# Two-layer convolution on one core: the first layer-1 tiles of an image are normalised one step later

**Trace summary.** The page is one execution under the profiler, slowest core; times in us unless marked ns, Lnnn a source line. Parts: engine busy times, 40 slices in busy tenths (PEclk is TensorE's granted clock), DMA queues, the critical chain, the costliest instruction groups (busy, mean ns, idle before and its releaser), DMA issues.

```text
span 4459.3 us, 187881 instructions
## 1 busy us (share of the span) xinstructions
PE 4202.4 (94%) x77504; PEld 2044.7 (46%) x77504; DVE 4129.9 (93%) x8952; ACT 2838.0 (64%) x4719; POOL 2431.0 (55%) x2052
## 2 busy tenths in 40 slices
PE   3889999999999999999999999999999999999996
PEld 2434444444444444444444444444444444444442
DVE  7999999999999989899999998899999999999972
ACT  3556666666666656666666666666666666666654
POOL 2545555555555555555555555555555555555552
PEclk9999999999999999999999999999999999999999
DMA  6668889899898988889899998988999889987866
GB/s 191 161 146 228 237 232 245 233 243 243 234 245 235 253 220 231 236 232 248 238 247 239 243 241 217 245 234 232 247 237 251 238 235 247 237 230 203 220 171 177
DMA packets 350630, 1017.42 MB, mean 228 GB/s; under 512 B 74576, under 2 KB 93264, under 8 KB 349776
## 3 DMA queue, kind: packets, MB, share of 16 engines
q1 hardware_dynamic: 349776, 1005.33, 85.2%
HBM read 257.41 MB, written 134.22 MB: 88 GB/s over the span
## 4 chain that ended last, share of the span: by engine, by line
PE 70%; DVE 20%; issue 6%; DMA 1%; ACT 1%; SPq 1%; POOL 1%; DVEq 0%; ACTq 0%; POOLq 0%
PE p_l L894 18%; PE p_v L894 18%; PE p_dil L904 16%; PE p_pool L914 12%; PE p_w L885 3%; PE p_misc L865 3%; DVE image L586 2%; DVE beats L526 2%; DVE bst L405 2%; DVE rw L619 2%; DVE p_v L613 1%; DVE image L602 1%; DVE rw L625 1%; DMA seams<-norm 1%; DVE diff L547 1%
## 5 line engine op out<-in xcount | busy, mean ns | idle before, releaser
L796 POOL TENSOR_TENSOR norm<-scaled,norm 128x512 f16<-128x512 f32 x1024 | 1142.6, 1116 | 1373.2 <-ACT norm L717 1373.2
L754 ACT ACTIVATE rw<-p_w 128x512 f32<-128x512 f32 x1024 | 555.5, 594 | 1365.2 <-PE p_pool L885 1360.7
L894 PE MATMUL p_l<-norm,w_l 128*32 128x512 f16 x9216 | 1093.2, 380 | 40.1 <-DVE image L602 22.0
L894 PE MATMUL p_v<-seams,w_v 128*32 128x512 f16 x9216 | 1119.4, 386 | 4.6 <-issue 4.5
L894 PE MATMUL p_v<-norm,w_v 128*32 128x512 f16 x9216 | 1118.6, 387 | 0.5 <-issue 0.5
L894 PE MATMUL p_l<-seams,w_l 128*32 128x512 f16 x9216 | 1095.2, 380 | 1.6 <-issue 1.6
L904 PE MATMUL p_dil<-dil_wins,w_v 128*32 128x512 f16 x18432 | 1090.7, 378 | 4.5 <-issue 4.4
L803 POOL TENSOR_TENSOR base<-base,rw 128x512 f32<-128x512 f32 x512 | 655.7, 1281 | 544.1 <-DVE rw L619 543.3
L707 ACT ACTIVATE scaled<-image,coef 128x512 f32<-128x512 f32 x1024 | 838.4, 819 | 114.9 <-POOL norm L796 69.7
L717 ACT ACTIVATE norm<-image,coef 128x512 f16<-128x512 f32 x1024 | 832.9, 813 | 3.2 <-DMA seams<-norm 3.2
L914 PE MATMUL p_pool<-norm,w_pool 128*32 128x512 f16 x6144 | 757.5, 380 | 16.0 <-ACT rw L754 13.0
(11 more groups left out here) (92 smaller groups left out, 5805.0 us busy)
## 6 DMA issues: line engine op xcount, KB each, us to landing
seams<-norm SPq DMA_DIRECT2D x832, 325.0 KB, 5.6
dil_wins<-norm SPq DMA_DIRECT2D x1856, 130.0 KB, 3.6
image<-in_x SPq DMA_DIRECT2D x256, 512.0 KB, 5.7
out_y<-image SPq DMA_DIRECT2D x256, 512.0 KB, 4.1
xs<-in_x SPq DMA_DIRECT2D x468, 256.0 KB, 6.3
seams<-norm SPq DMA_DIRECT2D x192, 260.0 KB, 4.5
dil_wins<-norm SPq DMA_DIRECT2D x192, 97.5 KB, 2.9
seams<-norm SPq DMA_DIRECT2D x192, 65.0 KB, 4.3
```

The source lines that it names most:

```text
L754: nc.scalar.activation(rw[m][:], spread_bank(m)[:], ACT.Copy, scale=UNSCALE[m]).then_inc(rw_ready, 1)
L796: nc.gpsimd.tensor_tensor(dst[:, :, LO, :], scaled[layer][:], dst[:, :, HI, :], ALU.subtract).then_inc(lo_ready[layer], 1)
L894: last = mm(dst[b * C:b * C + C, :, :], weights[:, kw, wp, tap * C:tap * C + C], rows, start=m == 0, stop=m == len(todo) - 1)
```

**Old kernel.**

| what | value |
|---|---|
| median of 3 executions | 4460.93 us (4456.98 to 4466.43) |
| profiled execution: its time, its span | 4461.04 us, 4459.3 us |
| TensorE matmul busy | 4202.4 us, 94% |
| VectorE busy | 4129.9 us, 93% |
| ScalarE busy | 2838.0 us, 64% |
| GpSimd busy | 2431.0 us, 55% |
| mean granted TensorE clock | 0.992 |

**Computes.**

```python
def layer0(x):                       # xn = group_norm(x)
    g = mean(xn, axis=(2, 3)); h = relu(g @ gw1.T + gb1)
    logits = (h @ gw2.T + gb2)[:, :, None, None] + einsum('bchw,nc->bnhw', xn, sw) + sb
    w = softmax(logits); w = top-2 of 4 kept, divided by their sum      # per pixel
    return (xn * w[0] + conv3x3(xn, k1, kb1) * w[1]
            + conv3x3(xn, k2, kb2, dilation=2) * w[2] + avgpool3x3(xn) * w[3])
x = x + layer0(x)
x = x + conv3x3(group_norm(x), weight, bias)
```

**Patch.** In the step with the image's event no layer-1 tile is split any more (two were, at its end). In the step behind it four are: in the first half one directly behind the operator weights (`early`) and one at the end of the half; in the second half again one directly behind the weights and the row of weights for the next step, and one at the end. GpSimd's low parts follow the same order.

```diff
+        def tile_of(s, tile):
+            return s - LAG + SPLIT1 + tile // TU, tile % TU
+
-        def split1_tiles(s, t):
-            if not has(s - LAG + SPLIT1):
+        def split1_tiles(s, t, early):
+            if not has(s - LAG + SPLIT1) or out0_event(s) is not None:
                 return ()
-            if out0_event(s) is None:
-                return (t,)
-            return ((), range(TU))[t]
+            if out0_event(s - 1) is not None:
+                return ((-TU, 1 - TU), (0, 1))[t][0 if early else 1:][:1]
+            return () if early else (t,)
...
-            def split1(s, t):
-                for tile in split1_tiles(s, t):
-                    split_tile(1, s - LAG + SPLIT1, tile)
+            def split1(s, t, early):
+                for tile in split1_tiles(s, t, early):
+                    split_tile(1, *tile_of(s, tile))
...
                     if t == 1 and has(s + 1) and out0_event(s) is None:
                         weights_row(s + 1)
+                    split1(s, t, True)
                     if has(s + SPLIT0):
                         split_tile(0, s + SPLIT0, t)
...
-                    split1(s, t)
+                    split1(s, t, False)
...
             def step(s):
                 for t in range(TU):
+                    for tile in split1_tiles(s, t, True):
+                        low_part(1, *tile_of(s, tile))
                     if has(s + SPLIT0):
                         low_part(0, s + SPLIT0, t)
                     if has(s):
                         add_weighted(s * TU + t)
-                    for tile in split1_tiles(s, t):
-                        low_part(1, s - LAG + SPLIT1, tile)
+                    for tile in split1_tiles(s, t, False):
+                        low_part(1, *tile_of(s, tile))
```

**Forecast.** TensorE was taken to be busy nearly all the time in the steady stretch, with VectorE close behind. Of 19.9 us of waits 11 us were credited: 4460.9 - 11 = 4450 us, range 4438 to 4463.

**Effect.** Run time went up by 0.6%.

| what | before | after |
|---|---|---|
| median of the executions | 4462.56 us (4) | 4490.73 us (4483.11 to 4491.31, 4) |
| ratio | 1 | 1.006, 95% interval 1.0043 to 1.0078 |
| profiled execution: span | 4459.3 us | 4489.5 us |
| VectorE, ScalarE, GpSimd busy | 4129.9, 2838.0, 2431.0 us | 4104.8, 2837.5, 2427.8 us |

The kernel is 0.6% slower, 28 us, where 0.25% faster was forecast.

What follows compares the result with a forecast made beforehand.

Steps and rivals of the forecast that it cites:

- The wait on ScalarE goes: Step ending an image's layer-0 statistics: weights come about 3 us earlier, so TensorE's 14 waits, 19.9 us in all, should go.
- ScalarE had room for the two splits: Step receiving the two moved splits: ScalarE's work is about 16 us in a step of 16.6, so it just fits.
- What that is worth in its own step: At the 14 waits: VectorE becomes the limit soon after, so about half is credited, 19.9 x 0.55 = 11 us.
- It adds nothing: Whole change: no cost, it only moves two splits into a step where ScalarE had room after the weights.
- The way to the other side that was named: Following step: later seam copies and late ScalarE cost TensorE 2 us more per image than saved, about 4480; slower 0.11.
- The queue seems able to bear it: First seam copy: the tile it waits for comes 1 to 2.5 us later, which the queue seems able to bear.

**Why the prediction was wrong.**

The loop works in steps of about 16 us, 16 to an image; the change acts once in each of 15 images, in the step in which the image's coefficients are ready. "Images 2 to 15" below are those of the steady stretch.

**The wait on ScalarE goes.** The prediction held that the next step's weights, made ahead of the two splits, come 3 us earlier and that TensorE's 14 waits for them (19.9 us) vanish. They did: the weight for the pooled product starts 2.9 instead of 6.35 us behind the same mark, and none of those waits is left. ScalarE had room for the two splits, as held: put at about 16 us of work in that step (the terms named there come to about 15), it was busy for 14.8 of 17.1 us.

**What that is worth in its own step.** About half of 19.9 us was credited, because VectorE would be the limit soon after. Here the sum was too low and wrong in its make-up: this step takes 16 us less over images 2 to 15, where 11 had been credited. In eight images it shrinks by about 1.8 us, more than the mean wait of 1.4 us. In the other seven it shrinks by 0.5 us at most, since TensorE's clock falls to 1.2 GHz for 3.4 us after a gap of mostly 1.4 us that is there with or without the change, and TensorE is then late by itself. The trace of before had it, and the mean of 1.4 us hid it: the wait in front of the pooled matmuls was 2.2 us in seven images, and 0.5 to 0.8 us in the seven in which the clock fell.

**"It adds nothing" is the step that failed.** The prediction let the change cost nothing, as it only moves two splits. It adds no instruction, but it moves GpSimd's and ScalarE's operations against VectorE's. Main cause of the 28 us: VectorE's small subtraction (128x128, two inputs in SBUF), which used to start within 0.01 us of the start of GpSimd's subtraction for the low part and to go first, now starts 0.06 us behind it in the eight images with the gain, and takes 1.18 instead of 0.28 us. VectorE had no slack to take that in (15.9 of 16.1 us busy in a step), so TensorE waits for it, and the loop then mostly stays in a rhythm of 17.0 us a step instead of 16.0, for two to seven steps and in the last image for more: 37 such steps after, 7 before, counted over steps +2 to +7 of each image. In those eight images 1.8 us are won and 3.3 us lost in the three steps behind. Over images 2 to 15 the steps +1 to +8 cost 48 us more than before; with GpSimd made to wait for that subtraction, once per image, they cost 13 us more, no step of 17.0 us is left in the trace, and the ratio to before falls from 1.006 (1.0043 to 1.0078) to 1.0017 (0.9993 to 1.0041). Four of that kernel's ten executions still took 4480 to 4488 us, and no trace tells why. In the kernel before, plus one idle memset, the only one of images 2 to 15 in which the subtraction lost the race ran at 17.0 us per step, the others did not. With GpSimd's low parts cut short the change is 13 us to the good (4391.69 to 4378.48 us, the intervals overlap).

What is not shown is why the rhythm lasts. With SyncE's seam copies put ahead of its loads, the subtraction lost the race in seven of images 2 to 15 and the next step took the same 17.8 us, but the one behind it 15.6 to 16.7 us and not 17.0.

The Trainium skill has a rule for the race, in "SBUF — State Buffer", sections "Who interferes with whom" and "SBUF: two separate sides": VectorE and GpSimd share a pair of ports under an exclusive lock, over which a VectorE operation with two SBUF inputs contends with a GpSimd operation that reads SBUF, and whichever starts first holds it for its whole instruction while the other fully blocks. The trace agrees in both directions, though not in every size: VectorE takes 1.18 instead of 0.28 us where GpSimd was clearly first and ends 0.15 us behind it, and GpSimd takes 1.22 to 1.26 instead of 1.09 us where VectorE was first, 0.13 to 0.17 us more beside a subtraction of 0.28 us. Which of them came first is not to be read from the recorded starts when these are 0.02 us apart or less.

**The way to the other side that was named,** late seam copies and a late ScalarE, 4480 us, had been given little weight. It came near the measured time, but the larger part of the loss has another mechanism. ScalarE was not late: TensorE waits nowhere in the steady stretch for its weights any more. The seam copies were, and this is the smaller part of the loss: TensorE's matmuls wait 8.9 us for them where they waited for none, and 17.8 us once GpSimd's wait has removed the slow rhythm. The last, over all images, is as much as the 16 us that were gained, and the cured kernel is no faster than before. That these waits are what eats the gain is the traces' reading; the run that should have shown it, with the queue in another order, made a new wait of 39.3 us for the image loads and was 0.7% slower than before, so it stays open.

**"The queue seems able to bear it"** was thus wrong too, and the prediction gave no row for it. The delay itself was sized about right: held to be 1 to 2.5 us, the first late seam copy starts 1.1 to 2.9 us later, counted from the start of the step in which the coefficients are ready. But the loop had moved ahead: in its own step the copy starts 7.7 to 7.9 us behind the step's start instead of 4.9, and the queue is back in its old place only three steps later.

**What to carry to other kernels.**

When two engines share something that is held for a whole instruction, a change that only moves one of them in time can cost more than it removes: look up which operations start within a tenth of a microsecond of one another before moving either, and give the tight pair an explicit order (here one wait per image took back most of the 28 us in the median). Where an engine is 99% busy, ask how much of that is instructions stretched by another engine; compare the duration of one form at its shortest with its mean. And after speeding up one step of a loop that runs an in-order DMA queue nearly full, count the queue's issues in that step first: the gain must pass through it.

**What the runs showed of the hardware.**

- A near tie between VectorE's and GpSimd's starts falls either way within one execution. In the kernel before plus the memset GpSimd's recorded start was up to 0.017 us ahead in images in which VectorE went first, and 0.022 us ahead in the one in which GpSimd did. Behind the one the loop ran at about 16.0 us per step, behind the other at 17.0, for six steps and more.
- About 600 of 4130 us of VectorE's busy time were time in which it was held up by GpSimd's low parts (3531.7 us with short ones, an estimate from this difference).
- After the same idle gap of 1.4 us TensorE's clock fell to 1.2 GHz for 3.4 us in some images and not in others, in one and the same execution: in 7 of 12 such images of the kernel before, in 6 of 10 of the kernel after.
